# A graph layer's first bias moved from TensorE to ScalarE, with the order of several queues changed

**Profile.** The page is one execution under the profiler, slowest core; times in us unless marked ns, Lnnn a source line. Parts: engine busy times, 40 slices in busy tenths (PEclk is TensorE's granted clock), DMA queues, the critical chain, the costliest instruction groups (busy, mean ns, idle before and its releaser), DMA issues. The chain is left out here.

```text
span 3042.4 us, 68061 instructions
## 1 busy us (share of the span) xinstructions
PE 2661.7 (87%) x15844; PEld 2058.5 (68%) x16089; DVE 2262.7 (74%) x3605; ACT 1683.1 (55%) x3431; POOL 2203.1 (72%) x2209
## 2 busy tenths in 40 slices
PE   0199999999999999997999999989998968888886
PEld 0177777777777777775666666666666648888886
DVE  6677777777777777775888788878887856666665
ACT  0166666666666666664555555545555536666664
POOL 7366666666666666665888888888888868888886
PEclk9999999999999999998999999999999979999999
DMA  0344444444444444444666566655555545555553
GB/s 20 101 147 150 148 148 148 148 152 151 148 149 150 151 151 151 151 145 130 175 172 176 167 172 172 172 167 170 171 169 171 171 126 185 186 188 186 188 186 129
DMA packets 333159, 474.54 MB, mean 156 GB/s; under 512 B 72742, under 2 KB 263569, under 8 KB 332714
## 3 DMA queue, kind: packets, MB, share of 16 engines
q1 hardware_dynamic: 264114, 374.12, 37.0%
q0 software_dynamic: 68992, 99.82, 13.6%
HBM read 265.45 MB, written 209.94 MB: 156 GB/s over the span
## 5 line engine op out<-in xcount | busy, mean ns | idle before, releaser
L715 POOL TENSOR_TENSOR half<-prod 128x512 f32<-128x512 f32 x392 | 503.7, 1285 | 299.3 <-DVE prod L814 274.7
L814 DVE TENSOR_TENSOR prod<-banks,h_scaled 128x1024 f32<-128x1024 f32 x392 | 477.6, 1218 | 258.1 <-PE banks L1045 171.5
L912 ACT ACTIVATE hn<-x_sb,nnmr,nrstd 128x256 f32<-128x256 f32 x784 | 406.7, 598 | 0.8 <-DVE nnmr L801 0.8
L939 ACT ACTIVATE sums<-banks 128x256 f32<-128x256 f32 x392 | 148.7, 379 | 397.7 <-DVE msg L823 389.8
L718 POOL TENSOR_TENSOR msg<-half 128x256 f32<-128x256 f32 x392 | 287.6, 734 | 98.3 <-POOL half L715 95.1
L748 POOL DMA_INDIRECT h1in<-sum,idx_sum x196 | 305.7, 1560 | 54.4 <-issue 49.3
L1064 PE MATMUL banks<-msg,same_dst 128*128 128x256 f32 x784 | 255.3, 407 | 82.9 <-DVE same_dst L831 72.7
L846 DVE SCALAR_TENSOR_TENSOR o1T_lo<-banks,o1T_hi 128x1024 fp32r<-128x1024 f32 x196 | 240.0, 1224 | 96.5 <-ACT o1T_hi L931 96.5
L1025 PE MATMUL banks<-hT_hi,root_hi 128*128 128x512 f32 x784 | 284.0, 443 | 1.1 <-DVE hT_lo L838 1.1
L786 DVE BATCH_NORM_STATS2 nbn<-x_sb 128x6 f32<-128x512 f32 x392 | 259.9, 704 | 19.4 <-DMA x_sb<-in_x 13.5
L724 POOL DMA_INDIRECT xe<-in_x,ecol x196 | 192.0, 979 | 102.3 <-issue 61.5
(11 more groups left out here) (172 smaller groups left out, 6186.4 us busy)
## 6 DMA issues: line engine op xcount, KB each, us to landing
x_sb<-in_x SPq DMA_DIRECT2D x196, 512.0 KB
out<-x_sb SPq DMA_DIRECT2D x196, 512.0 KB
sum<-sums SPq DMA_DIRECT2D x196, 256.0 KB
p_src<-psrc_out SPq DMA_DIRECT2D x98, 256.0 KB
h1in<-p_src SPq DMA_DIRECT2D x98, 256.0 KB
s1d<-sum SPq DMA_DIRECT2D x98, 256.0 KB, 2.9
s2d<-sum SPq DMA_DIRECT2D x98, 256.0 KB
etab<-edge_table SPq DMA_DIRECT2D x196, 32.0 KB
```

Of the source, the lines that this page charges most:

```text
L715: G.tensor_tensor(half[:, :], prod[:, u, 0:2 * D], prod[:, u, 2 * D:4 * D], op=ALU.add).then_inc(half_ready, 1)
L814: V.tensor_tensor(prod[:, u, :].rearrange("p (i b o) -> p i b o", o=DB, i=DB), psum[3][:, :].rearrange("p (i b o) -> p i b o", o=DB, i=DB) ...
L912: last = A(hn[:, q, :], x_sb[:, r % 4, q, :], ACT.Relu, scale=nrstd[:, q:q + 1], bias=nnmr[:, q:q + 1])
```

**Starting point.**

| what | value |
|---|---|
| median of 3 runs | 3046.86 us (3045.44 to 3048.88) |
| profiled execution, own time | 3044.13 us |
| profiled execution, span | 3042.4 us |
| TensorE (PE) matmul busy | 2661.7 us, 87% |
| VectorE (DVE) busy | 2262.7 us, 74% |
| GpSimd (POOL) busy | 2203.1 us, 72% |
| ScalarE (ACT) busy | 1683.1 us, 55% |

**Computes.**

```python
def rgcn_layer(x, src, dst, edge_type, W, root, bias):
    xj = x[src]
    out = x @ root + bias
    for r in range(16):
        mask = (edge_type == r)
        s = segment_sum(xj * mask[:, None], dst, N)
        h = s / maximum(segment_sum(mask, dst, N), 1.0)[:, None]
        out += einsum('nbi,bio->nbo', h.reshape(N, 64, 4), W[r]).reshape(N, 256)
    return out

h = maximum(layernorm(x), 0.0)
h = relu(rgcn_layer(h, src, dst, edge_type, W1, root1, bias1))
out = x + rgcn_layer(h, src, dst, edge_type, W2, root2, bias2)
```

**Patch.** The bias of the first product is no longer a matmul: ScalarE adds it as it evicts each of the two banks (relu of bank plus bias, the high part), and a second ScalarE operation subtracts the bias again (o1_less), so that DVE can form the low part from the bank, clamped at minus the bias. Both the eviction and DVE's low part are done one bank (128 x 512) at a time, and TensorE signals after each bank. ScalarE lists these ahead of and between the two square roots. The four inputs of an output of the edge product now stand side by side in the expanded weights, in prod and in half. DVE's addition of the residual goes behind the carry and the masks, and the edge root behind the low parts. GpSimd's read of the table in layer 2 goes behind the first message.

```diff
@@ -75,6 +75,7 @@
         root1_sb = sb("root1_sb", [P, K, D])
         root2_sb = sb("root2_sb", [P, K, D])
         bias1_col = sb("bias1_col", [P, K])
+        minus_bias1 = sb("minus_bias1", [P, K])
         bias1_parts = sb("bias1_parts", [P, 2 * D], BF16)
         bias2_parts = sb("bias2_parts", [P, 2 * D], BF16)
 
@@ -283,8 +284,8 @@
                                            (bias2_parts, b_f[1], 2 * D)):
                         part = w_low[:, :, 0:n]
                         if n == W:
-                            pdo(G.tensor_copy(w_r[:, :].rearrange("p (i b o) -> p i b o", o=DB, i=DB),
-                                             whole[:, :].rearrange("p (b i o) -> p i b o", o=DB, i=DB)))
+                            pdo(G.tensor_copy(w_r[:, :].rearrange("p (b o i) -> p b o i", o=DB, i=DB),
+                                             whole[:, :].rearrange("p (b i o) -> p b o i", o=DB, i=DB)))
                             for col in (from_16, from_32):
                                 pdo(G.tensor_copy(part[:, 0, :], w_r[:, :]))
                                 pdo(G.tensor_tensor(part[:, 1, :], part[:, 0, :], col[:, :].broadcast_to([P, W]), op=ALU.mult))
@@ -466,6 +467,7 @@
                     settle()
                     dve.sem_inc(kinds_ready, 1)
                     dve.wait_ge(consts_in, 15 * 16)
+                    do(V.tensor_scalar(minus_bias1[:, :], bias1_col[:, :], -1.0, None, ALU.mult))
                     for whole, hi, lo in ((root1_sb, root1_hi, root1_lo), (root2_sb, root2_hi, root2_lo)):
                         do(V.tensor_copy(hi[:, :, :], whole[:, :, :]))
                         settle()
@@ -556,8 +558,10 @@
         idx_sum = sb("idx_sum", [P, 2, 2], I32)
         same_dst = sb("same_dst", [P, 2, 2, P])
         prod = sb("prod", [P, 2, W])
-        half = sb("half", [P, W // 2])
+        half = sb("half", [P, D, 2])
         msg = sb("msg", [P, 2, 2, D])
+        o1_less = sb("o1_less", [P, K, Q * P])
+        o1_less_ready = sem("o1_less_ready")
         sums = sb("sums", [P, 2, 2, D])
 
         def nodes_of(t, g):
@@ -711,11 +715,12 @@
 
                 def message(e, er, u):
 
+                    four = prod[:, u, :].rearrange("p (n i) -> p n i", i=DB)
                     waits(pool, "pool", (prod_done, 2 * e + u + 1), (msg_ready, 2 * e + u))
-                    G.tensor_tensor(half[:, :], prod[:, u, 0:2 * D], prod[:, u, 2 * D:4 * D], op=ALU.add).then_inc(half_ready, 1)
+                    G.tensor_tensor(half[:, :, :], four[:, :, 0:2], four[:, :, 2:4], op=ALU.add).then_inc(half_ready, 1)
 
                     waits(pool, "pool", (half_ready, 2 * e + u + 1), (agg_done, 2 * e + u - 3))
-                    G.tensor_tensor(msg[:, er % 2, u, :], half[:, 0:D], half[:, D:2 * D], op=ALU.add).then_inc(msg_ready, 1)
+                    G.tensor_tensor(msg[:, er % 2, u, :].unsqueeze(2), half[:, :, 0:1], half[:, :, 1:2], op=ALU.add).then_inc(msg_ready, 1)
 
                 def gather_x(e, er):
 
@@ -762,9 +767,9 @@
                         read_table(PAIRS + 1, PAIRS + 1)
                         gather_sum1(PAIRS + 1, PAIRS + 1)
                         return
+                    message(e, er, 0)
                     if layer == 2 and next_pair(g, 2):
                         read_table(e + 2, er + 2)
-                    message(e, er, 0)
                     if layer == 1:
                         if next_pair(g, 2):
                             gather_x(e + 2, er + 2)
@@ -809,11 +814,11 @@
 
                 def product(e, u):
 
-                    h = h_scaled[:, u, :].rearrange("p (b i) -> p i b", i=DB)
+                    h = h_scaled[:, u, :].rearrange("p (b i) -> p b i", i=DB)
                     waits(dve, "dve", (wexp_done, 2 * e + u + 1), (h_ready, e + 1), (half_ready, 2 * e + u - 1))
-                    V.tensor_tensor(prod[:, u, :].rearrange("p (i b o) -> p i b o", o=DB, i=DB),
-                                    psum[3][:, :].rearrange("p (i b o) -> p i b o", o=DB, i=DB),
-                                    h.unsqueeze(3).broadcast_to([P, DB, B, DB]), op=ALU.mult).then_inc(prod_done, 1)
+                    V.tensor_tensor(prod[:, u, :].rearrange("p (b o i) -> p b o i", o=DB, i=DB),
+                                    psum[3][:, :].rearrange("p (b o i) -> p b o i", o=DB, i=DB),
+                                    h.unsqueeze(2).broadcast_to([P, B, DB, DB]), op=ALU.mult).then_inc(prod_done, 1)
 
                 def carry(e, er, u):
 
@@ -834,17 +839,17 @@
 
                 def hT_low_part(n):
 
-                    waits(dve, "dve", (hT_hi_ready, n + 1), (mm1_done, n))
+                    waits(dve, "dve", (hT_hi_ready, n + 1), (mm1_done, 2 * n))
                     V.tensor_tensor(hT_lo[:, :, :, :].rearrange("f k q p -> f q k p"),
                                     psum[0][:, :].rearrange("f (q k p) -> f q k p", q=Q, k=K),
                                     hT_hi[:, :, :, :].bitcast(F32).rearrange("f k q p -> f q k p"),
                                     op=ALU.subtract).then_inc(hT_ready, 1)
 
-                def o1_low_part(g):
-
-                    waits(dve, "dve", (o1_hi_ready, g + 1), (mm2_done, g))
-                    V.scalar_tensor_tensor(out=o1T_lo[:, :, :, :].rearrange("f k q p -> f (k q p)"), in0=psum[1][:, :], scalar=0.0,
-                                           in1=o1T_hi[:, :, :, :].bitcast(F32).rearrange("f k q p -> f (k q p)"),
+                def o1_low_part(g, m):
+
+                    waits(dve, "dve", (o1_less_ready, 2 * g + m + 1), (mm2_done, g))
+                    V.scalar_tensor_tensor(out=o1T_lo[:, m, :, :].rearrange("f q p -> f (q p)"), in0=P1[m][:, :],
+                                           scalar=minus_bias1[:, m:m + 1], in1=o1_less[:, m, :],
                                            op0=ALU.max, op1=ALU.subtract).then_inc(o1_lo_ready, 1)
 
                 def step(g, r, layer):
@@ -859,27 +864,29 @@
                         node_stats(g + 2, r + 2)
                     if layer == 1 and next_pair(g, 1):
                         edge_stats(e + 1, er + 1)
+                    if has_nodes(g):
+                        o1_low_part(g, 0)
                     if not known(g) or g + 2 < GROUPS:
                         node_root(g + 2)
+                    if has_nodes(g):
+                        o1_low_part(g, 1)
+                    if not known(g) or g + 1 < GROUPS:
+                        hT_low_part(g + 1)
                     if layer == 1 and next_pair(g, 1):
                         edge_root(e + 1)
-                    if has_nodes(g):
-                        o1_low_part(g)
-                    if not known(g) or g + 1 < GROUPS:
-                        hT_low_part(g + 1)
                     if has_pair(g):
                         product(e, 1)
-                    if has_nodes(g):
-
-                        waits(dve, "dve", (mm2_done, g + 1))
-                        x_g = x_sb[:, r, :, :].rearrange("p q d -> p (q d)")
-                        V.tensor_tensor(x_g, psum[2][:, :], x_g, op=ALU.add).then_inc(res_ready, 1)
                     if known(g) and g == PAIRS:
                         carry(PAIRS - 1, PAIRS - 1, 1)
                     elif first_sums(g):
                         carry(e - 1, er - 1, 1)
                     if has_pair(g):
                         masks(e, er)
+                    if has_nodes(g):
+
+                        waits(dve, "dve", (mm2_done, g + 1))
+                        x_g = x_sb[:, r, :, :].rearrange("p q d -> p (q d)")
+                        V.tensor_tensor(x_g, psum[2][:, :], x_g, op=ALU.add).then_inc(res_ready, 1)
                     if known(g) and g == GROUPS:
                         carry(e, er, 0)
                         carry(e, er, 1)
@@ -921,14 +928,20 @@
 
                 def save_hT(n):
 
-                    waits(act, "act", (xT_done, n + 1), (mm1_done, n))
+                    waits(act, "act", (xT_done, n + 1), (mm1_done, 2 * n))
                     A(hT_hi[:, :, :, :].rearrange("f k q p -> f q k p"),
                       psum[0][:, :].rearrange("f (q k p) -> f q k p", q=Q, k=K), ACT.Copy).then_inc(hT_hi_ready, 1)
 
-                def save_o1(g):
-
-                    waits(act, "act", (mm1_done, g + 1), (mm2_done, g), (o1_lo_ready, g))
-                    A(o1T_hi[:, :, :, :].rearrange("f k q p -> f (k q p)"), psum[1][:, :], ACT.Relu).then_inc(o1_hi_ready, 1)
+                def save_o1(g, m):
+
+                    waits(act, "act", (mm1_done, 2 * g + m + 1), (mm2_done, g), (o1_lo_ready, 2 * g))
+                    A(o1T_hi[:, m, :, :].rearrange("f q p -> f (q p)"), P1[m][:, :], ACT.Relu,
+                      bias=bias1_col[:, m:m + 1]).then_inc(o1_hi_ready, 1)
+                def save_less(g, m):
+
+                    waits(act, "act", (o1_hi_ready, 2 * g + m + 1))
+                    A(o1_less[:, m, :], o1T_hi[:, m, :, :].bitcast(F32).rearrange("f q p -> f (q p)"), ACT.Identity,
```

(27 more changed lines are left out.)

**Estimate beforehand.** Layer one was taken as bound by TensorE and ScalarE in lockstep, layer two by GpSimd. About 12 us gained over layer one's 98 steps, nothing in layer two or the third stage: 3,035 us, range 3,000 to 3,060.

**After the run.** The kernel now needs 0.61% more time.

The changed kernel took 3064.45 us (median of 5 runs, 3059.52 to 3071.79), the kernel before 3045.44 us beside it. The ratio is 1.0061, with a 95% interval of 1.0045 to 1.0078: slower by 0.6%, where faster by 0.4% was forecast.

A forecast was written before the change was run, and what follows sets the result against it.

The forecast's parts named there:

- a gain of 12 us in layer 1: Layer one: hT_hi starts 0.1 to 0.15 us earlier per step, about 12 us over 98 steps.
- the four operations on ScalarE would just fit into 1.23 us of idle time: Layer one, ScalarE before hT_hi: four operations replacing one eviction add 1.1 to 1.2 us, nearly equal to the idle time.
- A 512-column operation was taken at 0.5 us in the queue: ScalarE, layer one: about 0.5 us of a 0.60 us eviction adds to a queue; four make 2.0 us.
- TensorE would be relieved of two bias matmuls: Layer one, TensorE: 0.59 us per pair, about 0.4 us after overlap, leaves each step; TensorE alone would allow 40 us.
- Layer 2 is bound by GpSimd, whose sum does not change: Layer two: GpSimd is 9.1 us busy per step, about 10.9 us with idle time, the step's own length.
- a risk that half might take 0.3 us longer: Layer two, GpSimd: strided inputs cost 0.6 us in each of 97 steps, total about 3,093 us; slower had chance 0.25.
- A later residual gains nothing in layer 2: Layer two, DVE: earlier masks and later residual gain nothing while GpSimd binds.
- Moving the table read changes nothing: Layer two, GpSimd: moving the read (985 ns each, two per step) changes the order, not the busy sum.

**Why the prediction was wrong.**

The main cause of the measured outcome is the bias on ScalarE, through layer 1. Of the 20.3 us by which the profiled execution grew, 12.8 lie in layer 1, and they come and go with the bias: five kernels with it took 1231.4 to 1234.1 us there, five without it 1217.5 to 1218.9 us. Against the forecast, a gain of 12 us in layer 1, this is 25 of the 29 us by which the prediction (3035 us) missed.

Layer 2 grew by 5.8 us, the sum of effects that depend on each other: the new layout alone took 25.6 us off it, the bias on top put 13.2 back, and the late residual with the later table read added another 18.2. Taken in another order the shares differ. Without the bias, the other three parts alone already made the kernel 0.45% slower.

**Layer 1: the four operations on ScalarE would just fit into 1.23 us of idle time, and hT_hi, the eviction of the transposed nodes behind them, would start 0.1 to 0.15 us earlier.** This is the step that failed, by a term that was sized too small. A 512-column operation was taken at 0.5 us in the queue, from an eviction without a bias of 0.60 us. The evictions with a bias took 0.68 us and the subtractions 0.72 us. In the timeline of the changed kernel the four take 0.80, 0.63, 0.57 and 0.63 us up to the next operation, 2.63 us together, where 2.1 us were predicted; the single eviction had taken 0.91 us. hT_hi started 0.28 us later behind the eviction of the summed messages (sums), not earlier (3.34 against 3.06 us). The list ends in hTe, which TensorE needs: before, it never waited for hTe, now it waited 0.25 us a step. About half of the delay showed in the step, which grew by 0.13 us, and layer 1 by 12.8 us. Leaving the two subtractions out took 33 us off layer 1 and 47 us off the kernel, and TensorE's wait for hTe was gone.

The Trainium skill's "ScalarE: Activation LUTs", in "What ACT_TABLE_LOAD costs", states that each operand that points to a column of 128 values adds about 93 ns to an activation. The trace is near it: evictions of 128 x 512 from PSUM took 0.60 us without such a bias and 0.68 us with one. The subtraction took 0.72 us, but it reads SBUF, so its difference is not of the bias alone.

**TensorE would be relieved of two bias matmuls, but ScalarE would limit what that gives.** Right. TensorE's busy time fell by 40.6 us over the span and the kernel was slower all the same. Only with the two subtractions left out did layer 1 fall to 12.34 us a step, and there the second half eviction waited for TensorE.

**Layer 2 is bound by GpSimd, whose sum does not change.** GpSimd did bind before: between 1500 and 2200 us it waited for no transfer and for other engines 1.8 us in all. But its sum fell. With the layout alone half went from 1287 to 1046 ns in layer 2 and msg from 735 to 612 ns, 0.73 us less in a step, and GpSimd began to wait for others; the step fell by 0.24 us and the kernel by 25 us. The prediction named the layout only as a risk that half might take 0.3 us longer.

**A later residual gains nothing in layer 2.** It cost a good deal: 39 us on top of the layout. A term put at nothing was wrong here. The store of the output waits for the residual, the sync engine has the next edge tables behind that store, and GpSimd's table read waits for them. With the tables loaded ahead of the store about 25 us came back. An operation moved back on an engine with time to spare delayed a transfer that a third engine needed; that path was not followed in the prediction.

**Moving the table read changes nothing.** True with the residual in its old place (1.0014 without, 1.0016 with the move). With the late residual it gave about 21 us beside the bias, where GpSimd's waits for the tables fell from 32.5 to 4.7 us, and nothing without the bias (3062.57 us with the move, 3061.72 without).

The effects do not add up, since each part changes what the others wait for: the moved residual costs 1.3% beside the layout, 1.2% beside layout and bias, and 0.45% beside layout, bias and the later table read.

**What to carry to other kernels.**

Idle time on an engine in front of an operation can be filled only up to its length; add the starts, not the busy times, of what is put there, and price a form of instruction that the trace does not hold (here an eviction with a bias column) above the nearest one. When an operation is moved back on its engine, follow its signal into the lists of the engines that only issue transfers: what stands behind the waiting transfer is delayed with it. A change of several parts is best timed part by part: here the layout alone was 0.8% faster and the whole 0.6% slower. Where the parts act on each other, as in layer 2 here, one order of adding them gives one set of shares and no more; a cost that is the same in every combination, as the bias's in layer 1, is shown.

**What the runs showed of the hardware.**

GpSimd adds faster when its two inputs lie side by side. The same 512 additions in each of 128 partitions took 1.28 us with inputs 2 KB apart in a partition and 1.03 us with pairs of inputs 8 bytes apart; 256 additions took 0.73 us with inputs 1 KB apart and 0.61 us with neighbours. No run tells why.

A tiny VectorE operation with two inputs in SBUF was held until GpSimd's addition ended. It showed first in the kernel with layout, residual and table read but no bias: nnmr, 4 columns, took 1026 ns in the median between 1500 and 2200 us, against 163 ns before. In its timeline:

```profile
1808.28 0.59 DVE L802 SCALAR_TENSOR_TENSOR nnmr<-nbn,nrstd 128x4 f32<-128x4 f32 x1 [0.15 <-DVE nrstd L800]
```

```profile
1807.22 1.62 POOL L716 TENSOR_TENSOR half<-prod 128x512 f32<-128x512 f32 x1
```

The one ends at 1808.87, the other at 1808.84 us. In the whole change without its subtractions the same pair ended at 1804.91 and 1804.89 us. The later table read moves half onto nnmr's time; with the read in its old place nnmr was back at 163 ns. But the time of the kernel did not fall with it (1.0049 against 1.0045), so the hold cost no more than the later read gained.

The Trainium skill's "SBUF — State Buffer", in "Who interferes with whom", states that a VectorE instruction with two SBUF inputs contends with a GpSimd instruction that reads SBUF, and that the one that comes second blocks until the other is done. The two pairs of ends agree. VectorE's products, which read PSUM and one SBUF tile, showed nothing of the kind: they took 1218 ns in the mean before and after.
